# GpSimd adds up g in blocks of 512 columns, each as soon as it is written

## The diff under test

GpSimd's `to_esum` is called once for each block of 512 columns instead of once for a pair, and waits for that block of `g_all` alone. It no longer waits for the `g_lo` of the pair in front. The two halves of `esum` are now started by one copy each and added to by separate instructions, and the wait of an addition is on the one of the same half, two before. VectorE's wait before it writes `g_all` again is for both halves of pair p - 3.

```diff
--- before.py
+++ after.py
@@ -340,30 +340,26 @@
                 pool.tensor_tensor(xl16[:, 2 * q:2 * q + 2, :], xn[:, s:s + 2, :], xh16[:, 2 * q:2 * q + 2, :],
                                    ALU.subtract).then_inc(xl16_done, 1)
 
-            def to_esum(p):
-                g, jp = p // PG, p % PG
-                s = esum[:, :, :].rearrange("p h i -> p (h i)")
-                src = g_all[:, p % RG, :, :].rearrange("p h i -> p (h i)")
-                pool.wait_ge(stt_done, 2 * p + 2)
-                if p:
-
-                    pool.wait_ge(glo_done, p)
-                if jp == 0:
-                    if g == 0:
+            def to_esum(n):
+
+                g, j, p, h = n // NB, n % NB, n // 2, n % 2
+                pool.wait_ge(stt_done, n + 1)
+                if j < 2:
+                    if n == 0:
 
                         pool.wait_ge(xhi_done, PG)
                         pool.wait_ge(xlo_done, PG)
                         pool.wait_ge(rdot_done, NB)
                         pool.wait_ge(own_done, own_dots(1))
                         pool.wait_ge(xl16_done, PG)
-                    else:
+                    elif g:
                         pool.wait_ge(merge_done, g)
-                    pool.tensor_copy(s, src).then_inc(esum_done, 1)
+                    pool.tensor_copy(esum[:, h, :], g_all[:, p % RG, h, :]).then_inc(esum_done, 1)
                 else:
-                    pool.wait_ge(esum_done, p)
-                    pool.tensor_tensor(s, s, src, ALU.add).then_inc(esum_done, 1)
-                if jp == PG - 1:
-                    pool.wait_ge(esum_done, p + 1)
+                    pool.wait_ge(esum_done, n - 1)
+                    pool.tensor_tensor(esum[:, h, :], esum[:, h, :], g_all[:, p % RG, h, :], ALU.add).then_inc(esum_done, 1)
+                if j == NB - 1:
+                    pool.wait_ge(esum_done, n + 1)
                     if g:
                         pool.wait_ge(den_mm, g)
                     pool.tensor_tensor(etot[:, :].rearrange("p (k i) -> p k i", k=GB), by_block(esum[:, 0, :]), by_block(esum[:, 1, :]),
@@ -381,7 +377,8 @@
                 if q % 2 == 0 and q // 2 + 2 < len(BATCH):
                     to_rstd(q // 2 + 2)
             for p in range(NPAIR):
-                to_esum(p)
+                to_esum(2 * p)
+                to_esum(2 * p + 1)
                 for g in range(NG - 1):
                     if p == PG * g + PG + 10:
                         final(g)
@@ -611,7 +608,7 @@
                 if n < NB:
                     dve.wait_ge(cap_done, j // 2 + 1)
                 if n % 2 == 0 and p >= RG:
-                    dve.wait_ge(esum_done, p - RG + 1)
+                    dve.wait_ge(esum_done, 2 * (p - RG) + 2)
                     dve.wait_ge(ghi_done, p - RG + 1)
                     dve.wait_ge(glo_done, p - RG + 1)
                 dve.scalar_tensor_tensor(out=g_all[:, p % RG, n % 2, :], in0=e_ps[:, n % 2, :], scalar=cap[:, j:j + 1],
```

## What the kernel has to compute

```python
h = jnp.maximum(_layernorm(x, axis=-1), 0.0)
hs = h @ W_sa
scores = (hs @ a_sa[0, :256])[:, None] + (hs @ a_sa[0, 256:])[None, :]
e = jnp.where(adj != 0, jnp.exp(-leaky_relu(scores, 0.01)), 0.0)
attn = e / (jnp.sum(e, axis=1, keepdims=True) + 1e-05)
x_a = attn @ hs
x_b = adj @ (h @ W_gcnb) + b_gcnb
out = x + sigmoid(attn_a * x_a + attn_b * x_b)   # attn_a, attn_b: gates from adj @ h and h
```

## Baseline

| what | value |
|---|---|
| median of 3 runs | 674.5 us (673.79 to 675.12) |
| profiled execution | 673.97 us, span in the profile 672.2 us |
| TensorE busy | 642.6 us, 96% |
| VectorE busy | 514.3 us, 77% |
| ScalarE busy | 397.1 us, 59% |
| GpSimd busy | 379.9 us, 57% |
| TensorE busy from 90 to 650 us | 555.7 us of 560 us |
| chain that ended last | TensorE 93%, DMA 3%, VectorE 2% |

### One profiled run, no edit

The page is one execution under the profiler, slowest core; times in us unless marked ns, Lnnn a source line. Parts: engine busy times, 40 slices in busy tenths (PEclk is TensorE's granted clock), DMA queues, the critical chain, the costliest instruction groups (busy, mean ns, idle before and its releaser), DMA issues.

```text
span 672.2 us, 8971 instructions
## 1 busy us (share of the span) xinstructions
PE 642.6 (96%) x2967; PEld 435.1 (65%) x3016; DVE 514.3 (77%) x926; ACT 397.1 (59%) x603; POOL 379.9 (57%) x204
## 2 busy tenths in 40 slices
PE   4599899999999999999999999999999999999996
PEld 2144477667676676666667677667666676666785
DVE  3976799767787687858867599797976787566695
ACT  5576658465664645637556476573854565654663
POOL 5555455545465445654466456865485547545494
PEclk9699899999999999999999999999999999999999
DMA  8698965776677766956587555975688667776340
GB/s 331 212 338 307 367 221 191 258 225 215 192 257 266 225 193 221 331 199 201 206 271 276 171 176 187 330 250 187 192 274 274 215 191 238 247 246 193 122 157 32
DMA packets 45982, 154.35 MB, mean 230 GB/s; under 512 B 6256, under 2 KB 6896, under 8 KB 45936
## 3 DMA queue, kind: packets, MB, share of 16 engines
q1 hardware_dynamic: 22464, 79.70, 35.4%
q10 hardware_dynamic: 23472, 74.09, 32.9%
HBM read 149.56 MB, written 4.21 MB: 229 GB/s over the span
## 4 chain that ended last, share of the span: by engine, by line
PE 93%; DMA 3%; DVE 2%; issue 1%; POOL 1%; ACT 1%; ACTq 0%; DVEq 0%
PE attn_ps L792 17%; PE attn_ps L793 17%; PE attn_ps L794 17%; PE conv_ps L776 16%; PE conv_ps L775 14%; PE post_ps L818 2%; PE post_ps L820 2%; PE post_ps L819 2%; PE attn_ps L775 1%; DMA xin<-in_x 1%; PE attn_ps L776 1%; DMA raw<-in_adjt 1%; PE post_ps L862 1%; DMA wst<-in_wsat 1%; DVE junk L584 1%
## 5 line engine op out<-in xcount | busy, mean ns | idle before, releaser
L364 POOL TENSOR_TENSOR esum<-esum,g_all 128x1024 f32<-128x1024 f32 x120 | 295.1, 2459 | 241.5 <-DVE g_lo L624 240.2
L624 DVE TENSOR_TENSOR g_lo<-g_all,g_hi 128x1024 fp32r<-128x1024 f32 x128 | 196.7, 1536 | 81.1 <-ACT g_hi L447 80.6
L447 ACT ACTIVATE g_hi<-g_all 128x1024 fp32r<-128x1024 f32 x128 | 135.2, 1056 | 186.6 <-PE attn_ps L794 174.5
L792 PE MATMUL attn_ps<-g_hi,x_hi 128*128 128x512 f32 x508 | 209.0, 411 | 1.5 <-DVE s_lo L632 1.5
L793 PE MATMUL attn_ps<-g_hi,x_lo 128*128 128x512 f32 x508 | 198.6, 391 | 0.0
L794 PE MATMUL attn_ps<-g_lo,x_hi 128*128 128x512 f32 x508 | 198.4, 390 | 0.0
L617 DVE SCALAR_TENSOR_TENSOR g_all<-e_ps,cap,raw 128x512 f32<-128x512 f32 x256 | 178.9, 739 | 17.8 <-ACT e_ps L440 12.8
L440 ACT ACTIVATE e_ps<-lbc,nr 128x512 f32<-128x512 f32 x256 | 166.0, 678 | 21.3 <-DVE g_all L617 12.6
L776 PE MATMUL conv_ps<-raw,xl 128*128 128x512 bf16 x448 | 174.3, 389 | 3.5
L775 PE MATMUL conv_ps<-raw,xh 128*128 128x512 bf16 x403 | 157.7, 391 | 2.6 <-DMA raw<-in_adjt 2.6
L792 PEld LDWEIGHTS attn_ps<-g_hi,x_hi 128*128 128x128 f32 x508 | 95.4, 188 | 25.1 <-issue 1.9
(11 more groups left out here) (84 smaller groups left out, 474.7 us busy)
## 6 DMA issues: line engine op xcount, KB each, us to landing
raw<-in_adjt SPq DMA_DIRECT2D x128, 512.0 KB, 4.6
raw<-in_adjt ACTq DMA_DIRECT2D x128, 512.0 KB, 3.6
xres<-in_x SPq DMA_DIRECT2D x8, 512.0 KB, 6.5
xin<-in_x ACTq DMA_DIRECT2D x14, 256.0 KB, 6.0
xg<-in_x SPq DMA_DIRECT2D x7, 512.0 KB, 6.8
out<-xres SPq DMA_DIRECT2D x7, 512.0 KB, 3.9
lbc<-l_scratch ACTq DMA_DIRECT2D x8, 256.0 KB, 5.5
wraw<-in_weights ACTq DMA_DIRECT2D x1, 514.0 KB, 6.9
```

What stands on the lines that cost most here:

```text
L364: pool.tensor_tensor(s, s, src, ALU.add).then_inc(esum_done, 1)
L447: act.activation(g_hi[:, p % RH, :, :], g_all[:, p % RG, :, :], ACT.Copy).then_inc(ghi_done, 1)
L624: dve.tensor_tensor(g_lo[:, p % RH, :, :], g_all[:, p % RG, :, :], g_hi[:, p % RH, :, :].bitcast(F32), ALU.subtract).then_inc(glo_done, 1)
L792: pe.matmul(attn_ps[:, f, :], x_hi[:, j, cols], hi, start=(j == 0), stop=False)
```

## On the chip

Slower: a run takes 1.6% more time than it did.

The kernel after the change takes 685.3 us (median of 4 runs, 681.21 to 686.04), against 674.25 us before: a ratio of 1.016, with a 95% interval of 1.013 to 1.019. That is some 11 us slower. The profiled execution took 685.11 us, with a span of 683.1 us against 672.2 us, so the two profiles differ by 10.9 us.

The account below looks back on a forecast made before the run. The prediction took TensorE to bound the kernel, about 99% busy between 90 and 650 us. It summed 674.5 us + 0 in the middle + about 0.1 at the end = 674.6 us, between 671.5 and 679.

Parts of the forecast that it names:

- The two engines shut each other out while both work on SBUF alone.: GpSimd's additions against VectorE's g_lo: the addition from 427.51 kept 2.40 us, the g_lo from 427.80 took 3.19 us.
- No g_lo waits 2 us any more.: VectorE's g_lo after the change: halves of some 1.2 to 1.3 us were to end the 2 us waits.
- +0.1 to +0.4 us for each of 128 g_lo, 13 to 50 us of VectorE: VectorE's g_lo, each reached about 0.5 us into by a half begun under the second g_all: 13 to 50 us added.
- Inside its 158 us of idle time; three pairs of buffers stand between it and TensorE: VectorE's added time was to fit its idle time, with buffers shielding TensorE: 0 us on the path in the middle.
- The strongest way to the other side: Both halves get ahead of g_lo, which rises towards 3 us; kernel about 690 us; chance of slower overall 0.28.
- The end: 0 to 0.5 us.: Kernel's end: etot ready 663.70 us, matmuls 664.73 us; three further short GpSimd overheads fit in 1.0 us, adding 0 to 0.5.

## Looking back

### Why the prediction was wrong

The prediction was 674.6 us, no change; measured were 685.3 us, outside its range of 671.5 to 679 us. **The main cause: without the wait for g_lo, GpSimd's additions start just ahead of VectorE's dots (the dot products of the next group's rows) and g_lo, which cannot run beside them, and VectorE then reaches s_lo 3.7 us too late for TensorE.** (s_lo is what VectorE makes of a finished sum in PSUM, for TensorE to multiply by the weights.) With the wait put back alone, and the halves kept, the kernel took 674.1 us (ratio to before 1.0003, 0.9992 to 1.0014); with the whole addition kept and the wait alone removed, 685.8 us. So the removed wait is the loss, and the halves are free. With the change whole but only 32 of each 512 columns added, it took 673.6 us: the overlap of the two engines' work costs the time, not the waits as such.

- *"The two engines shut each other out while both work on SBUF alone."* Right. With the additions cut to 32 columns the dots with the gate rows fell from 977 to 441 ns. The Trainium skill says the same in "SBUF — State Buffer", section "Who interferes with whom": a VectorE instruction with two SBUF inputs contends with a GpSimd instruction that reads SBUF, and the one that is later blocks for the other's whole length. The trace agrees: with the whole addition kept and the wait removed, a dot of 0.41 us that began 0.19 us behind an addition of 2.52 us took 2.63 us. The same section says that a VectorE instruction with at most one SBUF input, outside its 2-port performance modes, does not contend; the trace agrees here too: `g_all`, with one input in PSUM, took 739 ns before and 737 ns after.
- *"No g_lo waits 2 us any more."* Wrong. The longest g_lo took 3.19 us before and 3.35 us after, against some 1.22 us free, and from 434 to 445 us four in a row took 2.2 us each.
- *"+0.1 to +0.4 us for each of 128 g_lo, 13 to 50 us of VectorE."* Right in size for g_lo, which grew by 0.19 us as a mean, but the sum counted g_lo alone. VectorE's dots over the next group's rows also have both inputs in SBUF. The 56 with the gate rows went from 416 to 977 ns and the 28 others from 864 to 1049 ns: 36.7 us more, above the 24.4 us of g_lo. They stand directly behind `g_all`, where the addition now begins. VectorE's busy time grew by 55.0 us in all.
- *"Inside its 158 us of idle time; three pairs of buffers stand between it and TensorE", and so 0 us on the path.* This is the step that failed: the overlap was taken from averages, and the way to TensorE through s_lo was left out. The idle time is an average. From 100 to 120 us VectorE was busy for 19.97 of 20 us before the change already, with the outputs of one group, the dots of the next and the pairs' own work in one queue. Each of the four pairs with dots took 0.7 to 1.2 us longer there, 3.9 us in all, and with no idle time to take it up VectorE was that much later at the end of the stretch. And the three buffers guard the attention matmuls only: TensorE also needs s_lo, which stands in VectorE's order behind the g_lo of pairs that TensorE has not come to. TensorE waited 3.7 us for it. The granted clock was 0.85 as a mean from 110 to 120 us, against 1.00 before: behind the stall, at 1.2 GHz instead of 2.4 GHz, six short matmuls came every 0.21 instead of 0.12 us and three long ones every 0.43 instead of 0.23 us, another 1.1 us.
- *The strongest way to the other side: VectorE needs about 5.3 us for a pair against TensorE's 4.9 us, about 690 us.* The direction was there, the place was not, and the sum does not hold: 0.4 us in each of 128 pairs would be 51 us, not 15. In most stretches the loss fell into VectorE's waits for g_hi, which shrank from 80.6 to 53.6 us. In the second and third of the pairs with dots VectorE took 5.4 to 5.8 us, though, against 4.2 to 4.7 us before. With the wait put back in the 28 pairs with dots alone the kernel took 677.0 us, so about 8 of 11 us are made there.
- *The end: 0 to 0.5 us.* Measured 0.6 us in the profile, just outside. 0.33 us of it is a wait of TensorE for g_lo at 668 us; none is from etot, which was ready 1.9 us ahead of its matmuls.

How the 10.9 us of the two profiles divide: 5.4 us between 83 and 124 us, in the first group's dots. From the s_lo at 74.59 us to the one that TensorE waited for VectorE took 33.6 us before and 39.2 us after; with the wait put back in the pairs with dots alone it took 33.5 us, with the wait removed in the first ten pairs alone 37.9 us, and that kernel took 680.9 us with the same stall of 3.7 us. Then 1.5 us ahead of 457 us. There VectorE has no idle moment from 399 to 446 us, and ScalarE, which needs each `g_all` done before it writes the next exponentials, waits for it more than before (39.0 us in the whole kernel against 12.6 us). ScalarE also issues the store and the load, in its own order, by which `lcol`, the next group's part of the scores, reaches all partitions as `lbc`. The store came at 430.02 us instead of 419.83 us, in both kernels 6 us or more behind the last dot that it needs, the load at 438.19 us instead of 427.17 us, and the first exponential of that group at 446.78 us instead of 435.81 us: 11.0 us late, against 8.8 us so far. That second chain is read from the traces and was not tested alone. With the wait in the first ten pairs only, the same place cost about 4 us instead of 1.5, so it seems to be partly hidden behind the first. Then 0.6 us at the end. The remaining 3.4 us lie ahead of 83 us: TensorE was already 0.9 us late at 70 us, before GpSimd began on `g_all` (71.6 us). It then waited 4.0 instead of 2.6 us for an adjacency tile, and ran 13 instead of 7 matmuls at the slow pace. How much of that belongs to the change stays open. The additions of those pairs are just as in the change in two other kernels: with the wait put back only in the pairs with dots the first attention matmul came at 78.0 us, and with the wait removed only in the first ten pairs at 80.3 us, against 79.8 us in the profile before. And the kernel with the whole addition and no wait lost 12 us with its first attention matmul at 80.3 us, so these 3.4 us are not needed for a loss of this size.

### What to carry to other kernels

A wait that looks redundant may hold one engine's SBUF work in the phase in which the other engine reads PSUM; before removing such a wait of GpSimd, list every instruction of VectorE with two SBUF inputs that follows the new starting point, the rare ones too. Judge VectorE's slack in the tightest stretch in which TensorE waits for something VectorE does in order, not by its share of the span. Three buffers of a tile cover only the instructions that wait for that tile; s_lo, a result between two phases, had no such lead.

### What the runs showed that had not been expected

- Who blocks is decided by a tenth or two of a microsecond (a dot from 97.69 us ahead of an addition from 97.84 us), in either direction. With a whole addition behind the second `g_all`, the first dot always won and kept 413 ns, and the next paid 2.2 us. With halves, one VectorE instruction slips in between two back-to-back additions, so one dot takes 1.08 us and the next 1.50 us.
- TensorE lost more than its stall. Behind idle times of 3.7 to 4.2 us it ran 9 to 15 matmuls at nearly twice their usual spacing, behind one of 1.9 us still 11, behind one of 1.5 us (at 380 us before) none. The length of the stall alone does not tell it: with the 32-column additions it ran none at that pace behind a wait of 3.4 us at 77 us.
- An addition of 32 columns still took 252 ns as the median, and two of 512 columns 2.55 us together, against 2.40 us for one of 1024.
